# Two batches' attention product in three fp16 products of rounded parts and rests

### What does this kernel compute?

```python
query = einsum('bnc,dc->bnd', ctx, Wq) + bq
key = einsum('bnc,dc->bnd', ctx, Wk) + bk
attention = softmax(einsum('bnd,bmd->bnm', query, key))
x = x + tanh(g_xattn) * einsum('bln,bmn->blm', layernorm(x), attention)   # the product that is changed
h = layernorm(x)
scores = softmax(h @ gate_w.T); w_e = top 8 of scores, zeros elsewhere
flat = w_e[:, inv_map]; scalar = flat.sum(-1)
soft = softmax(where(flat == 0, -1e9, flat))
xg = h[:, None, :] + einsum('ngi,ghi->ngh', soft, mask_up_w)
a = silu(einsum('ngh,gih->ngi', xg, gate_proj_w)) * einsum('ngh,gih->ngi', xg, up_proj_w)
y = einsum('ng,ngh->nh', scalar, einsum('ngi,ghi->ngh', a, down_proj_w))
out = x + tanh(g_ffn) * y
```

### What does the change do?

The attention of batches 2 and 3 is copied out of PSUM rounded to fp16 on ScalarE, and VectorE makes its rest; ScalarE makes the rounded part of the transposed x, and GpSimd its rest. The product of the two is then made with `split_mm`, as twelve fp16 matmuls in place of four float32 ones. For batch 2 it has the same place in TensorE's order; for batch 3 it stands in the fifth unit of batch 1, before the down product, instead of after the down product of the fourth. Batches 0 and 1 keep the float32 product.

```diff
--- before.py
+++ after.py
@@ -103,7 +103,8 @@
         rmax, rsum, rinv = sb("rmax", [P, T]), sb("rsum", [P, T]), sb("rinv", [P, T])
         att = sb("att", [P, T, L])
         xh2 = att
-        attT = sb("attT", [P, B, TB, L])
+        attT = sb("attT", [P, TB, TB, L])
+        attT_hl, xr_hl = sb("attT_hl", [P, 2, TB, L], F16), sb("xr_hl", [P, 2, KD, L], F16)
         xT_hi, xT_lo = sb("xT_hi", [P, KD, B * L], F16), sb("xT_lo", [P, KD, B * L], F16)
         lmax, lsum, linv = sb("lmax", [P, T]), sb("lsum", [P, T]), sb("linv", [P, T])
         score, rest, we = sb("score", [P, T, E]), sb("rest", [P, T, E]), sb("we", [P, T, E])
@@ -128,6 +129,10 @@
             first = O_BATCH + t // TB * PER_BATCH + O_X + t % TB * D
             return tok_sb[:, first:first + D]
 
+        def xT_batch(b):
+            first = O_BATCH + b * PER_BATCH + O_XT
+            return tok_sb[:, first:first + KD * L].rearrange("p (k n) -> p k n", k=KD)
+
         def xT_part(b, k, t):
             first = O_BATCH + b * PER_BATCH + O_XT + k * L + t * P
             return tok_sb[:, first:first + P]
@@ -175,6 +180,7 @@
         s_k, s_q = sem("k_ready"), sem("q_ready")
         s_kc0, s_kc, s_qc = sem("k0_copied"), sem("k_copied"), sem("q_copied")
         s_e, s_rmax, s_exp, s_att = sem("energy_ready"), sem("rowmax_ready"), sem("exp_ready"), sem("att_ready")
+        s_attTlo, s_xrhi, s_xrlo = sem("attT_lo_ready"), sem("x_hi_ready"), sem("x_lo_ready")
         s_attT, s_attTc, s_xm, s_x1 = sem("attT_ready"), sem("attT_copied"), sem("xm_ready"), sem("x1_ready")
         s_mv2, s_rstd2, s_xh2 = sem("mv2_ready"), sem("rstd2_ready"), sem("xh2_ready")
         s_x2T, s_x2hi, s_x2lo = sem("xh2T_ready"), sem("xT_hi_ready"), sem("xT_lo_ready")
@@ -333,6 +339,17 @@
                     for k in range(KD):
                         i = pe.matmul(mix_out(b, t), xT_part(b, k, t), attT[:, b, k, :],
                                       start=(k == 0), stop=(k == KD - 1))
+                    i.then_inc(s_xm, 1)
+
+            def mix_split(b):
+
+                pe.wait_ge(s_attTlo, b - 1)
+                pe.wait_ge(s_xrlo, b - 1)
+                for t in range(TB):
+                    m = slice(t * P, (t + 1) * P)
+                    for k in range(KD):
+                        i = split_mm(mix_out(b, t), xr_hl[:, 0, k, m], xr_hl[:, 1, k, m], attT_hl[:, 0, k, :],
+                                     attT_hl[:, 1, k, :], k == 0, k == KD - 1)
                     i.then_inc(s_xm, 1)
 
             def xh2_transpose(b):
@@ -533,7 +550,7 @@
             unit(5, 1)
             unit(5, 0)
             scalar_transpose(1)
-            mix(2)
+            mix_split(2)
             down(2)
             stack_transpose(1)
             down(3)
@@ -562,9 +579,9 @@
                         energy(b + 2)
                     elif i == 3:
                         att_transpose(b + 2)
+                    elif i == 4:
+                        mix_split(b + 2)
                 down(n - 2)
-                if b + 2 < B and i == 3:
-                    mix(b + 2)
             down(N_UNITS - 2)
             down(N_UNITS - 1)
 
@@ -599,7 +616,17 @@
 
             def attT_copy(b):
                 act.wait_ge(s_attT, b + 1)
-                act.copy(attT[:, b, :, :].rearrange("p k m -> p (k m)"), attT_bank(b)[:, :]).then_inc(s_attTc, 1)
+                if b < 2:
+                    act.copy(attT[:, b, :, :].rearrange("p k m -> p (k m)"), attT_bank(b)[:, :]).then_inc(s_attTc, 1)
+                else:
+                    act.wait_ge(s_xm, TB * b)
+                    act.copy(attT_hl[:, 0, :, :].rearrange("p k m -> p (k m)"), attT_bank(b)[:, :]).then_inc(s_attTc, 1)
+
+            def x_hi(b):
+
+                act.wait_ge(ld_xT[b], 16)
+                act.wait_ge(s_xm, TB * b)
+                act.copy(xr_hl[:, 0, :, :], xT_batch(b)).then_inc(s_xrhi, 1)
 
             def shift_x(b):
 
@@ -731,6 +758,7 @@
             mu_high(7)
             gate_tanh(3)
             exps(2)
+            x_hi(2)
             down_hi(3)
             shift_x(0)
             activation_high(2)
@@ -771,6 +799,7 @@
                         k_copy(b + 2)
                     elif i == 2:
                         exps(b + 2)
+                        x_hi(b + 2)
                     elif i == 3:
                         attT_copy(b + 2)
                 activation_high(n)
@@ -862,6 +891,11 @@
                 pool.wait_ge(s_ahi, n + 1)
                 pool.tensor_tensor(a_lo[:, n % A_SLOTS, 0:wide], act32[:, n % SLOTS, 0:wide],
                                    a_hi[:, n % A_SLOTS, 0:wide], ALU.subtract).then_inc(s_alo, 1)
+
+            def x_lo(b):
+
+                pool.wait_ge(s_xrhi, b - 1)
+                pool.tensor_tensor(xr_hl[:, 1, :, :], xT_batch(b), xr_hl[:, 0, :, :], ALU.subtract).then_inc(s_xrlo, 1)
 
             pool.memset(half[:, :], -0.5)
             step(pool.memset(pad[:, :, :].rearrange("p k w -> p (k w)").bitcast(F32), 0.0))
@@ -891,6 +925,7 @@
             down_lo(3)
             scale_rows(4)
             activation_low(2)
+            x_lo(2)
             shift(1)
             activation_low(3)
             down_lo(4)
@@ -906,6 +941,8 @@
                     shift(b + 1)
                 if i == 1 and b + 2 < B:
                     gain(b + 2)
+                if i == 3 and b + 2 < B:
+                    x_lo(b + 2)
                 if i == 5 and b + 2 < B:
                     root2(b + 2)
                 scale_rows(n)
@@ -960,6 +997,12 @@
                         r = slice(t, t + 1) if b == 0 else span(b)
                         step(dve.reciprocal(rinv[:, r], rsum[:, r]))
                     dve.tensor_scalar(att[:, t, :], att[:, t, :], rinv[:, t:t + 1], None, ALU.mult).then_inc(s_att, 1)
+
+            def attT_lo(b):
+
+                dve.wait_ge(s_attTc, b + 1)
+                dve.tensor_tensor(attT_hl[:, 1, :, :].rearrange("p k m -> p (k m)"), attT_bank(b)[:, :],
+                                  attT_hl[:, 0, :, :].rearrange("p k m -> p (k m)"), ALU.subtract).then_inc(s_attTlo, 1)
 
             def residual(b):
 
@@ -1100,6 +1143,7 @@
             products(3)
             scale_att(2)
             products(4)
+            attT_lo(2)
             slot_softmax(1)
             products(5)
             stack_lo(1)
@@ -1127,6 +1171,8 @@
                     elif i == 2:
                         row_max(b + 2)
                         scale_att(b + 2)
+                    elif i == 3:
+                        attT_lo(b + 2)
                     elif i == 4:
                         residual(b + 2)
                     elif i == 5:
```

### Where does the old version spend its time?

How to read it: one execution, slowest core, us unless ns; L and a number is a source line. 1 busy time by engine, 2 the same in 40 slices (tenths; PEclk the granted TensorE clock), 3 DMA queues, 4 the chain that set the end, 5 groups by cost and what they waited for, 6 DMA issues and landing times.

```text
span 145.2 us, 3178 instructions
## 1 busy us (share of the span) xinstructions
PE 135.0 (93%) x1202; PEld 115.0 (79%) x1202; DVE 86.0 (59%) x208; ACT 65.3 (45%) x154; POOL 83.2 (57%) x104
## 2 busy tenths in 40 slices
PE   6866798999998999999999999998999999999982
PEld 6645687777886889897788899886888988788861
DVE  0588879868967696944757385367285233422322
ACT  4296753677658541453554342605334415332120
POOL 3785951054999696974546075643654633664570
PEclk9999999999999999999999999999999999999998
DMA  4999980013520002453000013520000256400002
GB/s 108 358 402 403 388 350 7 0 25 123 189 96 0 2 0 32 168 189 108 7 0 0 0 29 110 186 103 0 5 0 4 43 172 219 142 0 0 0 0 72
DMA packets 10927, 14.67 MB, mean 101 GB/s; under 512 B 960, under 2 KB 8480, under 8 KB 10912
## 3 DMA queue, kind: packets, MB, share of 16 engines
q1 hardware_dynamic: 10624, 14.01, 28.0%
q10 hardware_dynamic: 288, 0.46, 1.3%
HBM read 13.06 MB, written 1.41 MB: 100 GB/s over the span
## 4 chain that ended last, share of the span: by engine, by line
PE 70%; ACT 6%; DVE 6%; POOL 5%; DMA 4%; issue 4%; POOLq 1%; SPq 0%; DVEq 0%; ACTq 0%
PE bank L290 17%; PE bank L292 16%; PE bank L291 16%; PE bank L427 5%; PE bank L334 4%; POOL act L857 3%; DMA scal_dram<-scalT 2%; PE bank L485 2%; DMA rows<-scal_dram 2%; PE bank L318 2%; PE bank L311 2%; PE bank L371 2%; PE bank L300 1%; ACT att L597 1%; POOL a_lo L863 1%
## 5 line engine op out<-in xcount | busy, mean ns | idle before, releaser
L857 POOL TENSOR_TENSOR act<-act,rows 128x512 f32<-128x512 f32 (+1 forms) x24 | 28.3, 1181 | 24.2 <-DVE act L1051 22.5
L863 POOL TENSOR_TENSOR a_lo<-act,a_hi 128x512 f16<-128x512 f32 (+1 forms) x24 | 26.1, 1090 | 15.5 <-ACT a_hi L679 15.5
L1047 DVE SCALAR_TENSOR_TENSOR act<-act,bank 128x512 f32<-128x512 f32 (+1 forms) x24 | 15.4, 641 | 32.1 <-ACT act L673 31.8
L679 ACT CAST a_hi<-act 128x512 f16<-128x512 f32 (+1 forms) x24 | 14.0, 583 | 33.6 <-POOL act L857 33.6
L290 PE MATMUL bank<-down_hl,a_hi 128*128 128x256 f16 x88 | 24.0, 273 | 0.5 <-POOL a_lo L863 0.5
L290 PE MATMUL bank<-xT_hi,up_hi 128*128 128x256 f16 x88 | 24.0, 273 | 0.0
L290 PE MATMUL bank<-xT_hi,gate_hi 128*128 128x256 f16 x88 | 24.0, 273 | 0.0
L291 PE MATMUL bank<-xT_lo,up_hi 128*128 128x256 f16 x88 | 24.0, 273 | 0.0
L292 PE MATMUL bank<-xT_hi,up_lo 128*128 128x256 f16 x88 | 24.0, 273 | 0.0
L291 PE MATMUL bank<-xT_lo,gate_hi 128*128 128x256 f16 x88 | 24.0, 273 | 0.0
L292 PE MATMUL bank<-xT_hi,gate_lo 128*128 128x256 f16 x88 | 24.0, 273 | 0.0
(11 more groups left out here) (120 smaller groups left out, 268.4 us busy)
## 6 DMA issues: line engine op xcount, KB each, us to landing
rows<-scal_dram SPq DMA_DIRECT2D x44, 128.0 KB
w<-in_weights SPq DMA_DIRECT2D x8, 352.0 KB, 6.5
tok_sb<-in_tok SPq DMA_DIRECT2D x8, 256.0 KB, 6.6
out<-tok_sb SPq DMA_DIRECT2D x8, 128.0 KB, 1.8
down<-in_downT SPq DMA_DIRECT2D x1, 896.0 KB, 10.3
down<-in_downT SPq DMA_DIRECT2D x1, 512.0 KB, 8.0
tok_sb<-in_tok SPq DMA_DIRECT2D x3, 128.0 KB, 7.8
scal_dram<-scalT SPq DMA_DIRECT2D x4, 88.0 KB
```

Source lines behind the costliest of these rows:

```text
L679: act.copy(a_hi[:, n % A_SLOTS, 0:width(n)], act32[:, n % SLOTS, 0:width(n)]).then_inc(s_ahi, 1)
L857: pool.tensor_tensor(act32[:, n % SLOTS, 0:wide], act32[:, n % SLOTS, 0:wide], by_row, ALU.mult).then_inc(s_a, 1)
L863: pool.tensor_tensor(a_lo[:, n % A_SLOTS, 0:wide], act32[:, n % SLOTS, 0:wide], a_hi[:, n % A_SLOTS, 0:wide], ALU.subtract).then_inc(s_alo, 1)
L1047: dve.scalar_tensor_tensor(act32[:, slot, 0:wide], act32[:, slot, 0:wide], 1.0, bank[GATE[r]][:, 0:wide], ALU.add, ALU.mult).then_inc(s_gp, 1)
```

### What were the times without the change?

| | |
|---|---|
| time, median of 3 | 147.45 us (147.03 to 148.38) |
| the profiled execution | 147.0 us, span 145.2 us |
| TensorE matmul (PE) | 135.0 us, 93% of the span |
| TensorE weight load (PEld) | 115.0 us, 79% |
| VectorE (DVE) | 86.0 us, 59% |
| GpSimd (POOL) | 83.2 us, 57% |
| ScalarE (ACT) | 65.3 us, 45% |
| the chain that ended last | PE 70%, ACT 6%, DVE 6%, POOL 5%, DMA 4%, issue 4% |

### What was predicted before the run?

The prediction took TensorE to bound the kernel: 1.2 us lost up to batch 2's transposes, its faster product included, less 0.42 us for batch 3, gave 0.8 us slower, 148.2 us, range 146.8 to 149.4.

### Did it help?

Slower: a run takes 1.6% more time than it did.

| | before | changed |
|---|---|---|
| time, median | 147.85 us | 150.18 us (149.71 to 150.48) |
| ratio | | 1.0157, 95% interval 1.0107 to 1.0207 |
| the profiled execution | 147.0 us, span 145.2 us | 150.41 us, span 148.6 us |
| TensorE busy | 135.0 us, 93% | 135.8 us, 91% |

The kernel became slower by 2.3 us: more than the 0.8 us that were forecast, and above the range, which ended at 149.4 us.

The account below looks back on a forecast made before the run.

Parts of the forecast that it names:

- The step that failed: GpSimd's rest of batch 2's x, some 1.2 us, placed at the two short shift rows, ahead of a_lo, delaying soft weights onward.
- the term for all that TensorE loses up to the transposes of batch 2's normalised x: TensorE up to those transposes: 1.2 us lost, the gain of batch 2's faster product already swallowed in it.
- The mechanism that was forecast instead: Batch 2's soft weights, stack, residual and normalisation come some 1.2 us later behind GpSimd's rest of x, so TensorE's transposes wait.
- The cast on ScalarE: Rounding of batch 2's x just ahead of the copy of weT, claimed to move TensorE and all behind it by 0.5 us.
- The rest of the attention on VectorE: VectorE's attT rest, about 0.6 us, before the scalars; claimed mostly swallowed in a row lasting 0.94 us till GpSimd's multiplication ends.
- The faster product: Twelve fp16 matmuls on TensorE take 1.31 us instead of 1.73: 0.42 us less for each of batches 2 and 3.

### Why was the prediction wrong?

The prediction said 0.8 us slower; measured were 2.3 us. Where a stretch is named below, it runs from the first down product of batch 0 (42.44 us in the kernel before) to the last matmul.

**The main cause.** The rest of batch 2's x is made by GpSimd in 1.15 us, behind two other pieces of over 1.1 us each, and TensorE, which carries the kernel, stands 1.76 us in front of the first matmul of batch 2's product until it is there. With that one piece of work moved ahead of the two, into idle time of GpSimd, the wait was gone, and the kernel took 148.08 us in place of 150.18, within its uncertainty the time of the kernel before (ratio 1.0012, 0.9968 to 1.0057). Of the 1.54 us that the stretch lost in the traces, the move gave 1.45 back.

**The step that failed.** The prediction put the rest of x on GpSimd where two short rows of the layer norm's shift stood, followed it to the soft weights, the stack, the residual and the normalisation, and let the product start on time. It never held the end of the rest against the start of the product that reads it. The rows of the kernel before were enough for that. GpSimd's a_lo, behind which the rest was put, and the float32 product:

```profile
51.26 1.16 POOL L863 TENSOR_TENSOR a_lo<-act,a_hi 128x512 f16<-128x512 f32 x1
...
51.74 1.89 PE L334 MATMUL bank<-attT,tok_sb 128*128 128x256 f32 x8
```

A piece of 1.15 us right behind that a_lo ends at 53.57, and the product started at 51.74, 1.83 us earlier. In the changed kernel it came 1.92 us late, 1.76 of them counted as idle. By that the term for all that TensorE loses up to the transposes of batch 2's normalised x, forecast as 1.2 us, measured 1.96: 0.52 at the copy of weT, 1.50 at the product, 0.06 back at the transposes.

**The mechanism that was forecast instead is real, but hidden.** With the same added work and a float32 product that reads none of it, the stack's transposes waited 0.50 us, those of the normalised x 0.25, and the whole stretch still lost 1.15 us. Up to the transposes of x it lost 1.58 us, where the forecast had 1.2: it named 0.5 us for the cast and some 1.2 for the rest of x, but its sum holds 1.2 for both, without a reason. So this term would have come out too small even if the product had not waited. In the changed kernel TensorE comes to these places so late that the results are ready. With the product made independent of the rest, in float32, the stretch was 0.39 us shorter; moving the work gave 1.45.

**The cast on ScalarE** ahead of the copy of weT, forecast as 0.5 us: TensorE's wait for that copy grew from 0.64 to 1.16 us, and with the cast moved behind it fell to 0.63. Right in size.

**The rest of the attention on VectorE**, forecast to be mostly swallowed: right. The row that scales the scalars lasted 0.94 us in the kernel before, as long as GpSimd's multiplication; in the changed kernel it began later and lasted 0.34 us, and TensorE's wait for the scalars stayed at 0.2 us. With this work in place and only the rest of x moved, the stretch lost 0.09 us, which the cast (0.52 more) and batch 3 (0.43 less) make up, so nothing is left for it. That a VectorE row ends with GpSimd's work shows again one step on: the row that makes the soft weights took 0.29 us before and 0.91 us in the changed kernel, where GpSimd's rest of x runs at the same time, till 55.88 us. The kernel before, then the changed kernel:

```profile
52.77 0.29 DVE L1026 TENSOR_TENSOR soft<-fexp,dinv 128x128 f32<-128x128 f32 x1
```

```profile
55.12 0.91 DVE L1069 TENSOR_TENSOR soft<-fexp,dinv 128x128 f32<-128x128 f32 x1
```

The Trainium skill, Advanced Engine Details and Errata, GPSIMD Details, says that GpSimd shares a read and a write interface with VectorE and conflicts with VectorE's instructions in a two-port mode or with two inputs in SBUF. These rows, which have two inputs in SBUF, agree with it.

**The faster product**, forecast as 0.42 us for each of two batches: twelve fp16 matmuls took 1.31 us in place of 1.73, as forecast. For batch 3 the gain arrived: alone, it made the stretch 0.43 us shorter. For batch 2 it didn't arrive. With the rest of x and the cast moved into idle time the stretch gained 0.43 us, the same as with batch 3 alone: the transposes of the normalised x had to wait 0.25 us for VectorE, where before they had started just as it was done.

**What stays open.** The stretch accounts for 1.54 of the 2.3 us. Ahead of it two traces of the kernel before differ by 1.41 us, so a late start alone doesn't tell the kernels apart. But in none of ten executions did the changed kernel, less the 1.54 us, come under a span of 146.4 us, as 32 of 54 of the kernel before do; in its two traces 0.45 and 0.21 us of the delay arise at GpSimd's multiplications with the scalars' rows between 36 and 41 us, in the first of them with a wait of 0.55 us for the transfer of these rows. Why, before anything of the change has run, no run shows.

### What carries over to other kernels?

Where a change turns one input into several made by different engines, write down for each input when it is ready and hold it against the start of its reader, before following anything further down; here the rows of the kernel before gave the delay to within 0.1 us (1.83 against 1.92). Put such preparation where the engine stands idle ahead of its turn, not next to the work that it logically belongs to: one line of order was worth 1.45 us. And a saving on the busiest engine counts only if what it waits for next comes earlier too.

### What did the runs show of the hardware?

The first projection, the same four matmul records after the same 35 warm-up matmuls, took between 1.08 and 2.02 us in the eight traces, and both of these values belong to the same program, while the profile gives a granted clock of 1.00 for that stretch in all eight. In the second trace of the kernel before, the first of its matmuls took 0.74 us; the last one in the first trace took 0.38. With a start that was up to 0.48 us later this moved the energies behind it by up to 1.42 us, and all that follows. The Trainium skill, TensorE: Matmul & The Clock Gate, What you observe, says that the point at which back-to-back matmuls come to nearly double their pace shifts from run to run; the spread of durations here fits that, though the granted clock in these traces doesn't show it. For comparing traces of a change of this size, distances counted from a matmul behind the start are of more use than the spans: 1.54 us came out twice, where the two spans were 148.6 and 148.0 us.

GpSimd's rest of x, a subtraction of 512 elements per partition, took 1.15 to 1.17 us in all the runs that had it. The Trainium skill, GPSIMD Engine Reference, Elementwise — side-by-side cycle accounting, gives about 2.6 cycles per element for an operation of two tensors; the measured time is close to what that makes of 512 elements at its 1.2 GHz, an estimate of 1.11 us.
